# The third router of the fourth layer: router held stationary in four column groups, logits turned back and added by groups of four token tiles

**Profiler page.** The page is one execution under the profiler, slowest core; times in us unless marked ns, Lnnn a source line. Parts: engine busy times, 40 slices in busy tenths (PEclk is TensorE's granted clock), DMA queues, the critical chain, the costliest instruction groups (busy, mean ns, idle before and its releaser), DMA issues. The chain is left out here.

```text
span 2232.6 us, 28489 instructions
## 1 busy us (share of the span) xinstructions
PE 1797.5 (81%) x9391; PEld 1137.9 (51%) x9395; DVE 1121.7 (50%) x1767; ACT 804.6 (36%) x1267; POOL 679.1 (30%) x474
## 2 busy tenths in 40 slices
PE   3757899999996896886599947983998996959990
PEld 1424344444445675345367736762443443948880
DVE  5785777677764776472422244556332443540002
ACT  4255344444444454663333333560111222612220
POOL 2311757799861200000011022001222443402215
PEclk9578899999998898897599977995998998559995
DMA  3001000000000000307211114014454885855433
GB/s 117 0 1 33 1 1 1 1 1 1 1 1 21 1 1 1 64 1 287 100 31 33 26 51 166 2 38 163 167 177 174 293 290 210 339 198 152 153 113 115
DMA packets 96935, 196.70 MB, mean 88 GB/s; under 512 B 19014, under 2 KB 59168, under 8 KB 96576
## 3 DMA queue, kind: packets, MB, share of 16 engines
q1 hardware_dynamic: 68704, 121.49, 14.7%
q0 software_dynamic: 21984, 73.55, 10.7%
q10 hardware_dynamic: 6144, 0.31, 0.2%
HBM read 131.61 MB, written 63.70 MB: 87 GB/s over the span
## 5 line engine op out<-in xcount | busy, mean ns | idle before, releaser
L1376 DVE TENSOR_REDUCE peak_l0nb<-aux_ps_l0nb 128x2 f32<-128x1024 f32 x123 | 149.8, 1218 | 104.2 <-PE aux_ps_l0nb L1128 104.1
L1297 ACT ACTIVATE probs_l0nb<-st_ps_l0nb 128x1024 f32<-128x1024 f32 x128 | 124.8, 1024 | 100.6 <-PE st_ps_l0nb L1159 100.5
L2842 PE MATMUL y_ps_l_up<-w_up_l3w,xT_l_up 128*128 x312 | 144.3, 606 | 6.7 <-issue 4.1
L2842 PE MATMUL y_ps_l_gate<-w_gate_l3g,xT_l_gate 128*128 x312 | 142.0, 599 | 0.4 <-issue 0.4
L2842 PE MATMUL y_ps_l_down<-w_down_l3n,xT_l_down 128*128 x624 | 142.0, 381 | 0.0
L1172 PE MATMUL out_ps_l0nb<-probs_l0nb,v_l0nb 128*64 128x512 f32 x512 | 135.2, 618 | 0.0
L2533 POOL DMA_INDIRECT xb_l_gate<-xn_scratch,tokengate_l3w x39 | 37.2, 954 | 286.1 <-issue 195.2
L2842 PEld LDWEIGHTS y_ps_l_down<-w_down_l3n,xT_l_down 128*128 128x128 f32 x624 | 116.4, 192 | 14.5
L1395 DVE TENSOR_TENSOR total_l0nb<-probs_l0nb 128x1024 f32<-128x1024 f32 x64 | 109.4, 1712 | 4.4 <-ACT probs_l0nb L1297 4.4
L2886 DVE COPY yb_l_gate<-y_ps_l_gate 128x1024 f32<-128x1024 f32 x39 | 47.7, 1224 | 104.6 <-PE y_ps_l_gate L2842 104.6
L2886 DVE COPY yb_l_up<-y_ps_l_up 128x1024 f32<-128x1024 f32 x39 | 47.8, 1225 | 101.8 <-PE y_ps_l_up L2842 101.8
(11 more groups left out here) (587 smaller groups left out, 4022.5 us busy)
## 6 DMA issues: line engine op xcount, KB each, us to landing
l_y_gate<-yb_l_gate SPq DMA_DIRECT2D x39, 512.0 KB, 3.2
l_y_up<-yb_l_up SPq DMA_DIRECT2D x39, 512.0 KB, 4.9
w_l2w<-L_ffn_w_dram SPq DMA_DIRECT2D x16, 1024.0 KB, 11.9
w_gate_l3g<-L_w_gateT_dram SPq DMA_DIRECT2D x8, 1024.0 KB, 14.3
w_up_l3w<-L_w_upT_dram SPq DMA_DIRECT2D x8, 1024.0 KB, 12.5
l_inter<-w_gate_l3g SPq DMA_DIRECT2D x16, 512.0 KB, 6.0
w_down_l3n<-L_w_downT_dram SPq DMA_DIRECT2D x8, 1024.0 KB, 10.6
l_y_down<-yb_l_down SPq DMA_DIRECT2D x39, 128.0 KB, 1.7
```

Of the source, the lines that this page charges most:

```text
L1297: nc.scalar.activation(probs[:, p % RING, :, :], st_ps[:, j, :, :], ACT.Exp, scale=DH ** -0.5)\
L1376: nc.vector.tensor_reduce(peak2[:, u % 2, r // 2, r % 2, :], row_banks(number)[0][:, :, :], AX.X, ALU.max).then_inc(aux_empty, 1)
L2842: last = nc.tensor.matmul(y_ps[:, r % 2, n * WIDE:(n + 1) * WIDE], xT[:, r % 2, c * P:(c + 1) * P], w[:, ds(e, 1), c, n * WIDE:(n + 1) * W ...
```

**Starting point.**

- median of 3 runs: 2239.5 us (2237.07 to 2240.58)
- profiled execution, its own time: 2234.42 us
- its span: 2232.6 us
- mean granted TensorE clock: 0.872 of full speed
- busy share of the span: PE / PEld / DVE / ACT / POOL: 81% / 51% / 50% / 36% / 30%
- stage `l3i`: first gather issued: 1879.47 us
- stage `l3i`: first transpose on TensorE: 1889.8 us
- stage `l3i`: copy of the finished logits out of PSUM: 1971.90 us

**Task.**

```python
def _moe_linear(x, router_w, expert_w):          # E = 8 experts, top 2
    logits = x @ router_w.T
    vals, idx = jax.lax.top_k(logits, K)
    probs = jax.nn.softmax(vals, axis=-1)
    ...
g = _moe_linear(xt, router_gate, w_gate)
u = _moe_linear(xt, router_up, w_up)
inter = jax.nn.silu(g) * u                       # 2048 tokens x 1024, float32
d = _moe_linear(inter, router_down, w_down)
```

**Patch.** The 1024 features are 8 blocks of 128. The router, padded from 8 to 32 columns, becomes the stationary operand, and the 128 tokens of `interT` move. Block m goes to column group m % 4, that is to partitions 32(m % 4) to 32(m % 4)+31 of the result, so each group adds up two of the eight blocks. Four tiles fill one 128x512 bank. VectorE copies the bank to SBUF, TensorE turns it back with four transposes, and VectorE adds the four groups' partial sums with one reduction that writes the logits of four tiles. The loop of VectorE is written out instead of run by a counter, and the copies and reductions stand between the tiles; the last copy and two reductions stand behind them.

```diff
--- before.py
+++ after.py
@@ -2961,13 +2961,18 @@
 
             u = S.xnT[:, :, 0:F]
             interT = S.xnT[:, :, F:2 * F].rearrange("p j (m q) -> p j m q", m=FC)
-            router = k2.sb("router", [P, FC, E])
+            TOKENS = NMM // P
+            GROUPS = P // ROUTER
+            router = k2.sb("router", [P, FC, ROUTER])
+            byT = k2.sb("byT", [P, 2, NMM])
             turn_ps = k2.ps("turn_ps", [P, 2, FC, P])
-            logit_ps = k2.ps("logit_ps", [P, NT, E])
+            byT_ps = k2.ps("byT_ps", [P, 2, NMM])
+            logit_ps = k2.ps("logit_ps", [P, 2, TOKENS, P])
             fetched = gathered(S, BUF)
-            (r_in, g_act, halved, mixed, inter_set, turned, turn_evac, logit_done, logit_evac, stored) = (
-                k2.sem(n) for n in ("r_in", "g_act", "halved", "mixed", "inter_set", "turned", "turn_evac", "logit_done",
-                                    "logit_evac", "stored"))
+            (r_in, r_clear, g_act, halved, mixed, inter_set, turned, turn_evac, logit_done, byT_evac, logit_turned, logit_evac,
+             stored) = (
+                k2.sem(n) for n in ("r_in", "r_clear", "g_act", "halved", "mixed", "inter_set", "turned", "turn_evac", "logit_done",
+                                    "byT_evac", "logit_turned", "logit_evac", "stored"))
             block = ctx2.enter_context(nc.Block())
 
             @block.gpsimd
@@ -3015,20 +3020,37 @@
                 dve.sem_inc(inter_set, 2)
                 dve.sem_inc(logit_done, 2)
                 dve.sem_inc(turn_evac, 2)
-                with dve.Fori(0, NT // BUF) as i:
+                nc.vector.memset(router[:, :, E:ROUTER], 0.0).then_inc(r_clear, 1)
+
+                def by_token(i):
+
+                    dve.wait_ge(logit_done, TOKENS * (i + 1) + 2)
+                    nc.vector.tensor_copy(byT[:, i % 2, :], byT_ps[:, i % 2, :]).then_inc(byT_evac, 1)
+
+                def sum_up(i):
+                    dve.wait_ge(logit_turned, i + 1)
+                    parts = logit_ps[:, i % 2, :, :].rearrange("p t (n e) -> p t e n", e=ROUTER)[:, :, 0:E, :]
+                    nc.vector.tensor_reduce(logits[:, i * TOKENS:(i + 1) * TOKENS, :], parts, AX.X, ALU.add).then_inc(logit_evac, 1)
+
+                for i in range(NT // BUF):
                     for j in range(BUF):
                         t = i * BUF + j
-                        gt = g[:, ds(t, 1), :].rearrange("p a f -> p (a f)")
+                        gt = g[:, t, :]
                         dve.wait_ge(halved, t + 1)
                         nc.vector.scalar_tensor_tensor(out=u[:, j % 2, :], in0=rows[:, j, 1, :],
-                                                       scalar=chances[1][:, ds(t, 1), 1],
+                                                       scalar=chances[1][:, t:t + 1, 1],
                                                        in1=rows[:, j, 0, :], op0=ALU.mult, op1=ALU.add).then_inc(mixed, 1)
                         dve.wait_ge(mixed, t + 1)
                         dve.wait_ge(g_act, t + 1)
 
                         nc.vector.tensor_tensor(gt, gt, u[:, j % 2, :], ALU.mult).then_inc(inter_set, 1)
-                dve.wait_ge(logit_done, NT + 2)
-                nc.vector.tensor_copy(logits[:, :, :], logit_ps[:, :, :]).then_inc(logit_evac, 1)
+                        if t % TOKENS == 2 and t >= TOKENS:
+                            by_token(t // TOKENS - 1)
+                        if t % TOKENS == 0 and t >= 2 * TOKENS:
+                            sum_up(t // TOKENS - 2)
+                sum_up(NT // TOKENS - 2)
+                by_token(NT // TOKENS - 1)
+                sum_up(NT // TOKENS - 1)
 
             @block.tensor
             def _(pe):
@@ -3039,20 +3061,39 @@
                         last = nc.tensor.transpose(turn_ps[:, t % 2, m, :], g[:, t, m * P:(m + 1) * P], S.ident[:])
                     last.then_inc(turned, 1)
 
+                def by_expert(t):
+                    pe.wait_ge(turn_evac, t + 3)
+                    i, j = divmod(t, TOKENS)
+                    if j == 0 and i >= 2:
+                        pe.wait_ge(byT_evac, i - 1)
+                    for m in range(FC):
+                        n = m % GROUPS
+                        last = nc.tensor.matmul(byT_ps[n * ROUTER:(n + 1) * ROUTER, i % 2, j * P:(j + 1) * P], router[:, m, :],
+                                                interT[:, t % 2, m, :], start=(m < GROUPS), stop=(m >= FC - GROUPS))
+                    last.then_inc(logit_done, 1)
+
+                def turn_logits(i):
+                    pe.wait_ge(byT_evac, i + 1)
+                    if i >= 2:
+                        pe.wait_ge(logit_evac, i - 1)
+                    for j in range(TOKENS):
+                        last = nc.tensor.transpose(logit_ps[:, i % 2, j, :], byT[:, i % 2, j * P:(j + 1) * P], S.ident[:])
+                    last.then_inc(logit_turned, 1)
+
                 pe.wait_ge(r_in, 16)
+                pe.wait_ge(r_clear, 1)
                 turn(0)
                 for t in range(NT):
                     if t + 1 < NT:
                         turn(t + 1)
-                    pe.wait_ge(turn_evac, t + 3)
-                    for m in range(FC):
-                        last = nc.tensor.matmul(logit_ps[:, t, :], interT[:, t % 2, m, :], router[:, m, :],
-                                                start=(m == 0), stop=(m == FC - 1))
-                    last.then_inc(logit_done, 1)
+                    by_expert(t)
+                    if t % TOKENS == 3 and t > TOKENS:
+                        turn_logits(t // TOKENS - 1)
+                turn_logits(NT // TOKENS - 1)
 
             @block.sync
             def _(sp):
-                sp.dma_start(router[:, :, :], A["L3_router_downT"].rearrange("(c p) e -> p c e", p=P)).then_inc(r_in, 16)
+                sp.dma_start(router[:, :, 0:E], A["L3_router_downT"].rearrange("(c p) e -> p c e", p=P)).then_inc(r_in, 16)
                 with sp.Fori(0, NT // BUF) as i:
                     for j in range(BUF):
                         t = i * BUF + j
```

**Forecast.** TensorE at 0.50 clock was taken to bound the stage, with the DMA next: last row near 1941 us plus 12 us of work puts the logits near 1953 instead of 1972, 19 us less, so 2220 us, range 2213 to 2229.

**Outcome.** The kernel now needs 1.0% less time.

| | before | changed |
|---|---|---|
| median of 4 runs | 2238.89 us | 2216.49 us |
| ratio, 95% interval | | 0.9899 [0.9883, 0.9915] |
| profiled execution, its span | 2232.6 us | 2213.5 us |
| mean granted TensorE clock | 0.872 | 0.885 |
| stage: first gather issued | 1879.47 us | 1878.91 us |

The change is 22.4 us, 1.0%, faster. Of the 19.1 us between the two profiled spans, the stage accounts for 18.0; it also began 0.6 us earlier, and what follows it kept its length (260.7 us before, 260.2 after).

The account below looks back on a forecast made before the run.

Parts of the forecast that it names:

- TensorE bound this stage at half clock: In the stage, TensorE binds at a granted clock of 0.50, its loads taking 5.3 us a tile; some 30 us removed.
- What the new product costs: The product with the router on TensorE, 16 passes of 128 columns in four groups: 1 to 1.7 us a tile.
- the estimate from a quarter of a grouped 512-column pass: One pass of the new product: a quarter of the columns of a 0.22 us pass, so about 0.06 us.
- the allowance for the load: One pass of the new product on TensorE: perhaps 0.1 us with its load, against about 0.06 without.
- The new bound: In the changed stage the DMA binds next: 25.2 MB at 417 GB/s and share 1.03, 60 us, 3.8 a tile.
- The end of the stage: Logits ready near 1953 us instead of 1972, taking 19 us off the path.
- The last gathered rows: In the stage's DMA traffic, from the first gather at 1879.5 us, the last row lands at about 1941 us.
- The work behind the last rows: After the last gather: scale, mix, product, transposes 2, evacuation, matmul 1.5, copy, turn, two sums and handovers, 12 us.
- the case for the other side: Without group overlap a pass costs 0.22 us, 3.5 us a tile; added turns and longer end bring 2245 us; slower: 0.02.

**Why the prediction was right, and where steps of it were not.**

The prediction was 2220 us, 19 us below the kernel before; 2216.5 us was measured, 22.4 below. A second measurement on another chip gave 19.0 us (2219.4 against 2238.4), and the profiled spans differ by 19.1.

**The main cause: TensorE bound this stage at half clock, and the change took it off.** Before, once the first product was there, TensorE was busy all of the time at a granted clock of 0.50 (1.2 GHz): 8 transposes and 16 recorded passes, some 5 us a tile, and the stage took 92.4 us. Afterwards it was busy 59 to 70% between 1900 and 1940 us and the stage took 74.4 us, 18.0 of the 19.1 us between the profiled spans. That it was TensorE and not traffic is shown by storing every product tile twice: in the kernel before, 8.4 MB more cost nothing (ratio 1.0002, 0.9991 to 1.0012).

**What the new product costs** was forecast at 1 to 1.7 us a tile and came to 1.08 at the lower clock and 0.64 at the full one; the estimate from a quarter of a grouped 512-column pass, 0.06 us, was close (0.07), the allowance for the load too careful. The load didn't show: 16 loads of 32 columns, 134 ns each in the mean, lay under passes of other groups, 7.8 us in all for 256. The Trainium skill ("TensorE: Matmul & The Clock Gate", section "LDWEIGHTS (loading the stationary operand)") has the load time grow with the columns loaded and not with the rows. The traces agree in direction for the columns: mostly at full clock, a load took 195 ns in the mean with 128 columns (the old orientation with a padded router) and 116 with 32 (the new one with all blocks in one column group). No run here varies the rows.

**The new bound** was forecast to be the DMA: 25.2 MB at 417 GB/s. It ran at 418 to 419 GB/s from 1900 to 1920 us, and storing every product tile a second time, free before, now cost 12 to 17 us and brought the stage to 85.7 us. An added 20 us was expected of it; the DMA had gaps that the extra traffic filled, a dip inside the stage and above all the end behind the last gathered rows. So the stage was DMA-bound for most of its length, not for all of it.

**The end of the stage** was forecast at 1953 us in the profile and came at 1953.3. That is luck in part, since two misses cancelled. The last gathered rows were forecast for 1941 us and came at 1943.6, where ScalarE's last scaling had waited for them. The forecast had taken 417 GB/s from the first gather on, where the first 15 us ran at 32 to 366, and it left a term out: VectorE's wait of 3.74 us ahead of the first sum in its loop delayed gathers, and the DMA fell to between 351 and 147 GB/s for some 7.5 us. The work behind the last rows was forecast at 12 us and took 9.7: the last tile's transposes took 1.10 us and its passes 0.65, near full clock (0.98 from 1947 to 1953.6 us), where 2 and 1.5 were allowed. Moving the sums one tile later removed the dip and shortened the stage in the trace to 71.7 us; the timed median, 2217.4 us, doesn't resolve it.

**The step that missed outright is the case for the other side.** It said that without overlap between column groups a pass would cost 0.22 us as before and the kernel would take 2245 us. That kept the clock at 0.50 for work of a different shape. With all eight blocks in one group, so no overlap at all, the kernel took 2221.7 us: the granted clock was 1.00 and the passes took 1.94 us a tile, not 3.5. So the missing overlap could not have made the change slow.

**The clock was the hidden half of the old bound.** With the old orientation and the same full loads kept, and the router only padded with zeros from 8 to 128 moving columns, the granted clock rose from 0.50 to 1.00 (from 1900 to 1950 us), the product's loads fell from 56.5 to 30.4 us, those of the untouched transposes from 27.7 to 15.2, and the kernel took 2213.6 us (0.9890 of the kernel before, 0.9868 to 0.9911), where the changed kernel on the same chip took 2219.4. Sixteen times the columns a pass were no slower than the whole change. The Trainium skill ("TensorE: Matmul & The Clock Gate", section "What's actually happening") says that throttled is the default state and that activity releases it. The padded run agrees, 0.50 at the start of the stage and 1.00 later. The kernel before does not: TensorE was recorded as 100% busy for most of 80 us and its granted clock stayed at 0.50. Why the chip treats the two shapes differently was not measured.

So there are two ways off the bound, each enough alone, and the change uses mostly the first: it makes TensorE's work so small (at 0.50 clock 1.97 us of transposes, 1.08 of passes and a quarter of 1.12 for turning back, 3.3 us a tile) that it fits under the DMA's 3.8 even at 0.50, a clock which the changed stage still had in part (0.50 to 0.84 between 1900 and 1940 us). The padded kernel does the old work at twice the clock: 1.09 us of transposes and 2.05 of passes, 3.1 us a tile.

**What to carry to other kernels.**

Read the granted clock beside the busy share: TensorE at 100% and 0.50 had two cures here, less work or a shape of the same work that was granted more, and padding a narrow moving operand is a test of the second in a few lines. Once a bound is removed, price the next one from the traffic of the stage; storing twice in both kernels shows cheaply which of them it binds. Where one engine picks up another's result inside its loop, place the pickup a tile behind the producer, or its wait can travel through the buffers to the DMA (1.8 to 2.8 us of the stage in the traces here, nothing that the times resolve).

**What the runs showed of the hardware.**

Where float32 matmuls with a full 128x128 stationary block and 8 moving columns filled TensorE together with the transposes, the granted clock was 0.50 over the whole 80 us; with 128 moving columns, most of them zeros, it was 1.00 from 1900 to 1950 us in a stage that was otherwise the same. And 16 passes of 32 stationary and 128 moving columns took 1.94 us at full clock in one column group, 0.64 us spread over four: a factor of 3.0.
